# First FFN step right behind the last attention batch, routing work spread around it

## The edit

The last batch has an order of its own (LAST) in which blocks 0 and 1 go through projection, residual, normalisation and, for block 0, routing between the scores and values of that batch. What follows it (END) holds the first two gate/up steps (block 0, block 1), the routing of block 1, the choice for blocks 0 and 1, and the projection of blocks 2 and 3. Their turning, normalisation, routing and shares stand between FFN steps 6 and 28. The projection has two matmuls for each half in place of four: SyncE packs two heads' rows into the 16 rows of every 32 that were padding. FFN weights come in five pieces, the first three (14 tiles) sent earlier than before, in the order of use. Tiles in SBUF and banks in PSUM are laid out anew.

```diff
--- before.py
+++ after.py
...
 
+LAST = [(w.split(".")[0], *map(int, w.split(".")[1:])) for w in """
+    last o.0 o.1 o.2 st.0 st.1 w.0 w.1 y.0 st.2 st.3 pv.0 x1.0 st.4 st.5 n.0 pv.1 y.1 q.0 st.6 st.7 pv.2 a.0 x1.1 st.8
+    st.9 pv.3 n.1 x2.0 st.10 st.11 q.1 r.0 pv.4 a.1
+    """.split()]
+
+END = [(w.split(".")[0], *map(int, w.split(".")[1:])) for w in
+       "last o.0 o.1 o.2 g.0 x2.1 r.1 c.0 c.1 g.1 s.0 s.1 y.2 y.3".split()]
+FIRST = 2
+
+X1_23, N23, Q23, A23, X2_23, R23, C23, P23, SHARES23 = 6, 8, 10, 12, 16, 20, 22, 24, 28
+
...
-        wq = sb("wq", [128, 2, D], F32)
...
+        wq = sb("wq", [128, 2, D], F32, early)
...
+        wdp = [[sb(f"wdp{p}{a}", [128, 2, 128], F32R) for a in range(2) if (p, a) != (1, 1)] for p in range(2)]
...
         owned_in = [sem(f"owned_in{p}") for p in range(NCB)]
         scale_done = sem("scale_done")
-        NWP = 4
-        WP = [(n * NH // NWP, (n + 1) * NH // NWP) for n in range(NWP)]
-        w_in = [sem(f"w_in{n}") for n in range(NWP)]
+
+        WP = [(0, 2), (2, 7), (7, 14), (14, 20), (20, NH)]
...
         def included(now, nxt, turn, kv, end):
 
+            if end and not nxt:
+                return LAST if now else END
             has = {"st": now, "pv": now, "u": nxt, "qb": nxt, "mx": nxt, "qm": nxt, "kv": kv, "last": end, "o": end,
                    **dict.fromkeys(("x3", "q3"), nxt and not now)}
             return [w for w in ORDER if (turn if w == ("vt", 2) else kv if w[0] == "vt" else has[w[0]])]
...
             for m, (a, z) in enumerate(WP):
-                if n < NH and TILES[n] in range(a, z):
+                if n in range(a, z):
                     eng.wait_ge(w_in[m], 16)
+
+        def two_banks(t, n):
+
+            if t >= 2:
+                return [stp[t % 2][:, 0, :], stp[t % 2][:, 1, :]]
+            three = [sbk[0][:, :], sbk[1][:, :], misc[:, :]]
+            return [three[2 * n % 3], three[(2 * n + 1) % 3]]
+
+        def turned_shares(t):
+            return (sbk[t] if t < 2 else stp[t % 2][:, 0, :])[0:E, 0:BLK]
+
+        def logits(t):
+            return (sbk[t] if t < 2 else stp[t % 2][:, 0, :])[0:TM, 0:4 * E]
...
@@ -437,24 +474,24 @@
 
-            sync.wait_ge(qs_done, B)
-            sync.wait_ge(kv_ready, 3 * B)
-            sync.wait_ge(kvin_in[0], 16 * (B // 2 + 1))
-            sync.wait_ge(kvin_in[1], 16 * (B // 2))
-            for n, (a, z) in enumerate(WP):
+            def pack(t):
+
+                sync.wait_ge(norm_step, 4 * 8 * (t + 1))
+                c = slice(t * BLK, t * BLK + BLK)
+                for g in range(G):
+                    sync.dma_start(attn[32 * g + DH:32 * g + 2 * DH, 0:2, c], attn[32 * g:32 * g + DH, 2:4, c]) \
+                        .then_inc(packed[t], 16)
+
+            def load_weights(n):
+                a, z = WP[n]
                 sync.dma_start(wmoe[:, a:z], w_moe[:, a:z]).then_inc(w_in[n], 16)
 
-            sync.wait_ge(st_ready, NC * (B - 1))
-            sync.wait_ge(vt_ready, 3 * B)
-            sync.wait_ge(k_cut, 9 * B)
-            sync.dma_start(resid[:, :, :], x_tr.rearrange("(h p) t -> p h t", p=128)).then_inc(resid_in, 16)
-
-            for t in range(NBLK):
-                sync.wait_ge(ct_done, t + 1)
-                sync.dma_start(shares[:, t * BLK:t * BLK + BLK], shareT[:, t * BLK:t * BLK + BLK]) \
-                    .then_inc(shares_out[t // 2], 16)
+            def send_shares(n):
+                for t in (2 * n, 2 * n + 1):
+                    sync.wait_ge(ct_done, t + 1)
+                    sync.dma_start(shares[:, t * BLK:t * BLK + BLK], shareT[:, t % 2 * BLK:t % 2 * BLK + BLK]) \
+                        .then_inc(shares_out[n], 16)
+                sync.wait_ge(shares_out[n], 32)
 
             def load_owned(n, per):
                 u = NPER * n + per
...
-            sync.wait_ge(x2_cut, NBLK)
-            sync.wait_ge(x2t_ready, NBLK)
-            sync.wait_ge(lg_ready, NBLK)
-            for n in range(NPASS):
-                sync.wait_ge(shares_out[n], 32)
-                for per in range(NPER):
-                    load_owned(n, per)
-                    if n and per == NCB - 1:
-                        send_out(n - 1)
-            send_out(NPASS - 1)
+            pack(0)
+            pack(1)
+
+            sync.wait_ge(qs_done, B)
+            sync.dma_start(resid[:, :, :], x_tr.rearrange("(h p) t -> p h t", p=128)).then_inc(resid_in, 16)
+            for n in range(3):
+                load_weights(n)
+            pack(2)
+
+            sync.wait_ge(kv_ready, 3 * B)
+            sync.wait_ge(kvin_in[0], 16 * (B // 2 + 1))
+            sync.wait_ge(kvin_in[1], 16 * (B // 2))
+            load_weights(3)
+            sync.wait_ge(st_ready, NC * (B - 1))
+            sync.wait_ge(vt_ready, 3 * B)
+            sync.wait_ge(k_cut, 9 * B)
+            load_weights(4)
+            pack(3)
+            send_shares(0)
+
+            sync.wait_ge(st_ready, NC * B)
+            sync.wait_ge(pv_ready, B)
+            for per in range(4):
+                load_owned(0, per)
+            for per in range(4, NPER - 1):
+                load_owned(0, per)
+            send_shares(1)
...
-            over_batches(pe, part)
...
             def project_out(t):
 
+                pe.wait_ge(packed[t], 16 * G)
+                if t == 0:
+
+                    pe.wait_ge(qmax_done, B)
+                    pe.wait_ge(v_done, 4 * B)
+                    pe.wait_ge(small_in, 32)
+                if t == 1:
+                    pe.wait_ge(x1_done, 1)
+                if t >= 2:
+
+                    pe.wait_ge(hid_step, 3 * (t - 2) + 1)
                 for h in range(2):
-                    if t:
-                        pe.wait_ge(res_done, 2 * t - 1 + h)
-                    for j in range(J):
-                        mm = pe.matmul(stp[0][:, h, 0:BLK], wo[:, j, h * 128:h * 128 + 128],
-                                       attn[:, j, t * BLK:t * BLK + BLK], start=(j == 0), stop=(j == J - 1))
+                    for j in range(J // 2):
+                        mm = pe.matmul(two_banks(t, 2 * t)[h][:, 0:BLK], wo[:, j, h * 128:h * 128 + 128],
+                                       attn[:, j, t * BLK:t * BLK + BLK], start=(j == 0), stop=(j == J // 2 - 1))
                     mm.then_inc(y_ready, 1)
 
             def turn_x1(t):
 
                 pe.wait_ge(res_done, 2 * (t + 1))
-                if t:
-                    pe.wait_ge(x1_done, 2 * t)
+                if t == 1:
+                    pe.wait_ge(x1_done, 2)
                 for a in range(4):
...
                         c0 = t * BLK + a * TM
-                        mm = pe.transpose(sbk[a // 2][0:TM, a % 2 * 256 + h * 128:a % 2 * 256 + h * 128 + 128],
+                        mm = pe.transpose(two_banks(t, 2 * t + 1)[a // 2][0:TM, a % 2 * 256 + h * 128:a % 2 * 256 + h * 128 + 128],
                                           resid[:, h, c0:c0 + TM], ident[:, :])
-                mm.then_inc(x1t_ready, 1)
+                    if a % 2:
+                        mm.then_inc(x1t_ready, 1)
...
             def turn_x2(t):
 
                 pe.wait_ge(x2n_done, 4 * (t + 1))
-                if t:
-                    pe.wait_ge(x2T_done, 2 * t)
-                for a in range(4):
-                    for h in range(2):
-                        mm = pe.transpose([obk, misc][h][:, a * TM:a * TM + TM],
-                                          x1nat[:, 4 * t + a, h * 128:h * 128 + 128], ident[0:TM, 0:TM])
-                mm.then_inc(x2t_ready, 1)
...
+                for h in range(2):
+                    for a in range(4):
+                        mm = pe.transpose(two_banks(t, 4 + t)[h][:, a * TM:a * TM + TM],
+                                          x1nat[:, 4 * (t % 2) + a, h * 128:h * 128 + 128], ident[0:TM, 0:TM])
+                    mm.then_inc(x2t_ready, 1)
...
-            project_out(0)
-            project_out(1)
-            turn_x1(0)
-            project_out(2)
-            turn_x1(1)
-            turn_x2(0)
-            project_out(3)
-            turn_x1(2)
-            route(0)
-            turn_x2(1)
-            turn_x1(3)
-            route(1)
-            turn_x2(2)
-            route(2)
-            turn_x2(3)
-            route(3)
-            pe.wait_ge(res_done, 2 * NBLK)
-            pe.wait_ge(x1_done, 2 * NBLK)
-            for t in range(NBLK):
-                turn_shares(t)
-
-            pe.wait_ge(score_done, 2)
-            pe.wait_ge(ct_done, NBLK)
-            pe.wait_ge(x2_cut, NBLK)
+            def gate_up(s):
+                n, k = divmod(s // 2, NH)
+                t = 2 * n + s % 2
+                p = s % 2
+                if s >= 2:
+
+                    pe.wait_ge(hid_step, 3 * (s - 2) + 1)
+
+                if s - p == FIRST:
+                    pe.wait_ge(res_done, 6 + 2 * p)
+                elif s - p == X1_23:
+                    pe.wait_ge(x1_done, 6 + 2 * p)
+                elif s - p == X2_23:
```

(226 more changed lines are left out.)

101 lines of the change are left out of this document (39 added, 62 removed).

## What the kernel has to compute

```python
# T = 32 * 56 = 1792 tokens of width 256; 32 batches with a context of 1500 rows each
# attention: 16 query heads over 4 key/value heads, head width 16, f32 results
x = x + xattn(layernorm(x), ctx, ctx, mask, Wq, Wk, Wv, Wo)     # softmax(QK^T/4 + alibi) V, then @ Wo
# FFN: 32 experts of width 96, the best 6 of each token, and a shared one of width 192
h = layernorm(x)
scores = sigmoid(h @ gate_w)
topk_w, topk_i = top_k(scores, 6)
topk_w = topk_w / (sum(topk_w) + 1e-20)
combine = sum(one_hot(topk_i, 32) * topk_w[..., None], axis=1)
routed = einsum('tef,efd,te->td', silu(h @ wg) * (h @ wu), wd, combine)
shared = (silu(h @ sg) * (h @ su)) @ sd
x = x + routed + shared
```

## Where the time went without the edit

| what | us |
|---|---|
| median of 3 runs | 1261.58 (1257.43 to 1261.98) |
| the profiled execution, its own time | 1260.13 |
| its span in the trace | 1258.2 |
| TensorE busy in the span | 1189.4 (95%) |
| VectorE, ScalarE, GpSimd busy | 849.8, 605.7, 603.5 |
| last batch alone on TensorE begins | 800.6 |
| first matmul of the wo projection begins | 816.36 |
| first gate/up matmul of the FFN begins | 870.71 |

### Its profile

The page is one execution under the profiler, slowest core; times in us unless marked ns, Lnnn a source line. Parts: engine busy times, 40 slices in busy tenths (PEclk is TensorE's granted clock), DMA queues, the critical chain, the costliest instruction groups (busy, mean ns, idle before and its releaser), DMA issues.

```text
span 1258.2 us, 25717 instructions
## 1 busy us (share of the span) xinstructions
PE 1189.4 (95%) x8516; PEld 826.1 (66%) x8516; DVE 849.8 (68%) x1673; ACT 605.7 (48%) x981; POOL 603.5 (48%) x542
## 2 busy tenths in 40 slices
PE   5782999999999999999999999897999999999998
PEld 3341555655555565655556555456899999899997
DVE  7761778878878788877887887457545445544454
ACT  4251666666666666666666666524222222222221
POOL 3261454554544545545455455004555655555554
PEclk9796999999999999999999999996999999999999
DMA  7887554554545455455455454903222314122310
GB/s 208 231 215 179 144 149 130 168 135 130 164 129 167 127 134 162 134 144 156 123 171 133 128 167 129 369 28 70 63 52 58 74 45 102 44 60 50 84 44 30
DMA packets 96509, 158.21 MB, mean 126 GB/s; under 512 B 11482, under 2 KB 80458, under 8 KB 95930
## 3 DMA queue, kind: packets, MB, share of 16 engines
q1 hardware_dynamic: 96370, 157.54, 45.8%
q10 hardware_dynamic: 96, 0.10, 0.0%
HBM read 131.50 MB, written 26.10 MB: 125 GB/s over the span
## 4 chain that ended last, share of the span: by engine, by line
PE 89%; DVE 4%; DMA 3%; SPq 1%; ACT 1%; POOL 1%; issue 1%; POOLq 0%; DVEq 0%; ACTq 0%
PE stp L746 20%; PE sbk L544 14%; PE misc L558 13%; PE obk L523 13%; PE stp L508 11%; PE sbk L732 5%; PE misc L567 4%; PE obk L732 2%; PE misc L732 2%; PE stp L652 2%; DMA k_parts<-kparts 1%; PE sbk L576 1%; PE stp L616 1%; DVE maxp L1159 1%; DMA q_parts<-qparts 1%
## 5 line engine op out<-in xcount | busy, mean ns | idle before, releaser
L1159 DVE TENSOR_REDUCE maxp<-sbk 112x1 f32<-112x512 f32 (+1 forms) x768 | 485.5, 675 | 127.9 <-PE sbk L544 124.8
L796 ACT ACTIVATE probs<-stp 128x896 f32<-128x896 f32 (+1 forms) x384 | 337.7, 915 | 104.2 <-PE stp L508 100.7
L948 POOL TENSOR_TENSOR kres<-kvf,kparts 64x512 f32<-64x512 f32 (+1 forms) x96 | 108.3, 1128 | 384.7 <-ACT kvf L787 384.7
L544 PE MATMUL sbk<-kst,qs 109*112 109x512 bf16 (+1 forms) x768 | 265.6, 386 | 14.8 <-DVE maxp L1159 6.4
L746 PE MATMUL stp<-x2parts,wgup 128*128 128x448 f32 x1224 | 270.0, 369 | 0.7 <-issue 0.7
L746 PEld LDWEIGHTS stp<-x2parts,wgup 128*128 128x128 f32 x1224 | 230.6, 189 | 23.8 <-issue 2.3
L558 PE MATMUL misc<-kvin,wkv 128*128 128x512 f32 (+1 forms) x384 | 200.1, 604 | 10.1 <-DMA wkv<-w_kv 8.7
L508 PE MATMUL stp<-qb,kst 109*128 109x224 bf16 (+1 forms) x1536 | 205.3, 260 | 2.5 <-ACT probs L796 2.5
L508 PEld LDWEIGHTS stp<-qb,kst 109*128 109x128 bf16 (+1 forms) x1536 | 150.9, 101 | 84.5 <-issue 35.2
L916 ACT ACTIVATE silu<-stp 128x448 f32<-128x448 f32 (+1 forms) x104 | 56.7, 546 | 280.2 <-PE stp L746 280.2
L523 PE MATMUL obk<-probs,vaug 128*32 128x224 f32 (+1 forms) x3072 | 190.1, 359 | 0.0
(11 more groups left out here) (110 smaller groups left out, 999.7 us busy)
## 6 DMA issues: line engine op xcount, KB each, us to landing
kvin<-ctx_tr SPq DMA_DIRECT2D x32, 1500.0 KB, 6.3
kst<-k_parts SPq DMA_DIRECT2D x64, 192.0 KB
owned<-shares SPq DMA_DIRECT2D x32, 336.0 KB, 5.5
k_parts<-kparts SPq DMA_DIRECT2D x64, 128.0 KB, 3.1
kst<-k_parts SPq DMA_DIRECT2D x64, 128.0 KB
owned<-shares SPq DMA_DIRECT2D x32, 224.0 KB, 4.8
kst<-k_parts SPq DMA_DIRECT2D x32, 178.5 KB
qst<-q_parts SPq DMA_DIRECT2D x8, 672.0 KB, 9.8
```

The costliest lines, as they stand in the source:

```text
L544: pe.matmul(sbk[u % 2][0:TQ, 0:ks], qs[n][:, q * TQ:q * TQ + TQ], kst[n][:, q // 2, k0:k0 + ks], start=True, stop=True).then_inc(s_ready, 1)
L796: nc.scalar.activation(probs[c % NPROB][0:ks, :].rearrange("k (a n) -> k a n", a=2), stp[c % 2][0:ks, :, 0:448], ACT.Exp).then_inc(exp_don ...
L948: nc.gpsimd.tensor_tensor(kres[:, 0:ts], kvf[n][0:64, 0:ts], kparts[n][:, 0, 0:ts], ALU.subtract).then_inc(k_cut, 1)
L1159: nc.vector.tensor_reduce(maxp[:, q, t:t + 1], sbk[w[1] % 2][0:TQ, 0:THIRD[t][1]], AX_X, ALU.max).then_inc(max_done, 1)
```

## Measured

Faster: a run takes 1.7% less time than it did.

The kernel after takes 1239.05 us (median of 4 runs, 1237.4 to 1240.1) against 1261.48 us (median of 4, 1257.43 to 1261.98) before: a ratio of 0.983, 95% interval 0.9815 to 0.9845, so 20 to 23 us less. The forecast was 1241 us, 1230 to 1253.

What follows compares the result with a forecast made beforehand. The prediction held that TensorE has work but its order leaves it waiting. At best 32 us would go, against losses of 12 to 14 us; it expected 20 us less: 1241 us, 1230 to 1253 in 8 cases of 10.

Steps and rivals of the forecast that it cites:

- Half of the wo matmuls goes for certain, 12.5 us, all on the path: First wo to first gate/up matmul: 64 wo matmuls take 24.9 us, all on the path; halving them saves 12.5 us.
- The last batch will be paced by ScalarE, 5 us above its TensorE work: Last batch: added copies, cuts, square roots and four table loads make ScalarE and chained waits pace it, some 5 us lost.
- Block 1's routing, choice and shares stand nearly bare, 4 us: Behind the last batch: block 1's routing, choice and shares have almost no other work beside them, some 4 us lost.
- Four insertions drain the pipeline for 1 to 1.5 us each, 5 us in all: Among the FFN steps: each of four insertions empties the pipeline for 1 to 1.5 us, 5 us lost in all.
- best case of 32 us: Most that could go: 27 us before the first gate/up matmul, 2 in the last batch, some 3 in first FFN steps.
- three losses: New waits: last batch some 5 us, block 1's work behind it some 4, FFN insertions 5; sum given as 12 to 14.
- 18.88 us at a clock of 0.63: TensorE's work in the second half before the first gate/up matmul; estimated at some 12 to 13 us at 2.4 GHz.
- the first FFN steps: Start of the FFN: ran at a clock of 0.84 while their pipeline filled; some 3 us to be gained.
- The way to a slower kernel: Last batch and FFN: TensorE gaps bring 1.2 GHz for long, losses exceed 32 us, near 1275 us; slower given 0.04.

## Looking back

### Why the prediction was right, and where its steps were not

**The main cause.** The forecast was 1241 us and the kernel took 1239.05. From the last batch on TensorE is busy 96% of the time before (438.9 of 456.9 us), and the change took 12.5 us of matmuls and about 8 us of waits and low clock out of these 457 us. Two causes of like size make the gain. The wo matmuls were halved: with them doubled again in the new order the kernel takes 1250.85 us against 1239.05, 10.9 us of it by the traces counted from the same event. The rest is the order of the work with the loads that go with it, 9.8 us by the traces: with the matmuls doubled the kernel is still at 0.9906 of the kernel before. In that order TensorE's work stands beside the chains over ScalarE and VectorE, so that the last batch has not a single gap (20.86 us busy of 20.86). What the earlier weight pieces and the new layout of the tiles do by themselves was not measured.

**"Half of the wo matmuls goes for certain, 12.5 us, all on the path": nearly right in the new order, wrong by itself.** In the new order it is worth 10.9 us. In the old order the packing, even with the residual loaded early, gave 4.5 to 5.4 us of the 12.5 (ratio 0.9957). The second half of the middle stage is paced by VectorE there, 21.1 us busy of 25, with TensorE's clock at 0.62, and some 2.4 us more went to the last block's packing copies, which landed late behind the weights. With the old order of loads the packing made the kernel 6 us slower (1.0051). The prediction counted both parts together, so its sum held. Measured one by one they do not add up to it: 5 for the packing and 10 to 12 for the order make 15 to 17, not the 21 measured. With the copies in time it would be 17 to 20, by the same estimate, so how far the two parts really depend on each other stays open.

**"The last batch will be paced by ScalarE, 5 us above its TensorE work": wrong, it was 0.** ScalarE is busy 18.37 of 20.86 us there, but the first two table loads (809.3 to 812.1 us) fall beside wo matmuls (808.2 to 811.3 us) and the next two (820.0 to 822.8 us) beside the first gate/up step (820.7 to 823.5 us), work of TensorE that waits for no exponential.

**"Block 1's routing, choice and shares stand nearly bare, 4 us": mechanism right, size 5 to 6.** TensorE idles 2.9 us of the 20.05 behind the last batch. The gate/up step behind the gaps took 4.82 us at 1.2 GHz in place of 2.73, 2.1 more, and the eight matmuls that turn the shares 1.58 us in place of the 0.93 of the run with doubled matmuls, 0.6 more.

**"Four insertions drain the pipeline for 1 to 1.5 us each, 5 us in all": the size was right, the mechanism was not.** TensorE idled 0.3 + 2.7 + 0.9 = 3.9 us between 852 and 960 us, and the step behind the longest gap took 4.18 us against 2.6, 1.6 more. Two of the four insertions (the first turning, the routing) caused nearly none of it. The gap of 2.5 us stands before a gate/up step that has no insertion at all: VectorE normalises blocks 2 and 3 in two consecutive steps, and is late with the hidden tile.

**The sum.** The forecast took a best case of 32 us less losses of 12. Its three losses add up to 14 (5 + 4 + 5), so it stood at the low end of its own range of 12 to 14. Measured they are 0 + 5.6 + 5.5 = 11.1 us, which leaves 20.9; the traces differ by 20.6 from the same event on. The best case is rough as well: 18.88 us at a clock of 0.63 are 11.9 at full clock, not 12 to 13, so 1 us more could go; the first FFN steps, 10.43 us at 0.84, had 1.9 us to give back with their idle time, not 3; and the 1.7 us in which TensorE stood still between the last batch and the first wo matmul were left out. So the closeness of the forecast is in part luck: 5 us too much for the last batch stood against 2 us too little behind it and a total taken 2 us too low.

**What the overlap is worth, by part.** With nothing of blocks 0 and 1 inside the last batch the kernel took 1246.4 us, 6 to 9 us more. With blocks 2 and 3 in one piece before FFN step 4 it took 1249.7 us, 9 us more: that piece lasts 22.0 us and TensorE works for 12.7 of them, at 0.61 of its clock.

**What the prediction missed: half the gain hangs on the order of the loads.** It named the residual's load nowhere. With the residual (1.8 MB) behind three pieces of weights and not ahead of them, the kernel took 1252.1 us, 11 to 15 us more: VectorE waited 14.3 us for it, TensorE 11.5. In the kernel before, the residual landed at 821.7 us and was used at 821.9, while TensorE was at the wo matmuls of the first block until 822.6. The new order wants it at 802.4 us and has it at 802.0, just in time. The Trainium skill ("DMA: Bandwidth & Descriptors", section "Two DMAs through the same engine are not ordered") says that descriptors in one queue of one DMA engine start in order. This case agrees: four packing copies of 56 KB, sent behind 10 MB of weights that were still under way, landed after 13.6 to 14.8 us, at 829.5 to 832.3 us, about when the last of the weights did (831.4), and twelve sent before the weights after 2.2 to 2.9 us.

**The way to a slower kernel** (low clock for a long stretch of the FFN, 1275 us) did not come: the clock was 0.83 over the 20 us behind the last batch and 0.92 between 890 and 912 us, and 1.00 in the stretches between and behind them.

### What to carry to other kernels

Work that one engine is spared shows in full only where that engine has no wait to fall into: measure what paces the stretch without it (here VectorE and one load) before counting it, and try the saving together with an order that leaves that engine no wait. Work of a later stage is best put beside the last, poorly filled piece of the stage before, in short blocks that wait for nothing; and an earlier consumer needs its load moved ahead of the big transfers, or one wait can take half the gain, as it did here.

### What the runs showed of the hardware that I had not expected

Some VectorE instructions on SBUF take longer when a GpSimd instruction is under way. All engines in order of time, the kernel after:

```profile
881.50 1.16 POOL L1148 TENSOR_TENSOR scaled<-silu,owned 128x448 f32<-128x448 f32 x1 [1.16 <-ACT silu L1017]
881.58 1.10 DVE L1207 TENSOR_TENSOR newt<-newt,var 112x4 f32<-112x4 f32 x1
...
888.53 0.16 DVE L1207 TENSOR_TENSOR newt<-newt,var 112x4 f32<-112x4 f32 x1
...
888.97 1.15 POOL L1148 TENSOR_TENSOR scaled<-silu,owned 128x448 f32<-128x448 f32 x1 [1.24 <-ACT silu L1017]
...
889.13 2.50 DVE L1211 TENSOR_SCALAR x1nat<-x1nat,mv,rstd 112x256 f32<-112x256 f32 x4
...
892.22 4.18 PE L808 MATMUL stp<-x2parts,wgup 128*128 128x448 f32 x12 [2.47 <-DVE hid L1373]
```

A product of 4 elements took 1.10 us, until 882.68, where GpSimd's instruction ended at 882.66; the same instruction took 0.16 us at 888.53, when GpSimd was idle. Four normalising operations took 2.50 us beside GpSimd, and 1.38 us at 822.57 without it. The Trainium skill ("SBUF — State Buffer", section "Who interferes with whom") says that the two share a pair of SBUF ports; that a VectorE instruction with two inputs in SBUF or in a 2-port mode contends with GpSimd for it; and that in a 2-port mode whichever issues first holds the pair for its whole instruction while the other waits. The trace agrees: the product with two inputs, started 0.08 us behind GpSimd's, ended 0.02 us after it.

In the kernel before, VectorE paid this in the chain that paces the second half of its middle stage (VectorE and then GpSimd in order of time):

```profile
848.74 3.18 DVE L1083 TENSOR_SCALAR x1nat<-x1nat,mv,rstd 112x256 f32<-112x256 f32 x4
...
849.69 2.07 POOL L994 TENSOR_TENSOR x2parts<-x2T,x2parts 128x896 fp32r<-128x896 f32 x1 [5.59 <-ACT x2parts L873]
```

The four blocks' normalising operations took 1.38, 3.18, 3.18 and 4.05 us there, the last three beside GpSimd's work for another block or on the weights. The last two of these fall in that second half, so 4.5 of its 23.6 us of VectorE work are this wait, an estimate from these rows.

In the kernel after, the cast, the split and the normalisation ahead of TensorE's gap at 892 us took 0.95, 1.60 and 2.50 us beside GpSimd's work, against 0.39, 0.62 and 1.38 elsewhere in the trace. That is 2.7 us more, about the gap of 2.5. The gap came at the same step, 2.47 to 2.50 us long, in all three runs that kept the spreading of blocks 2 and 3 (wo matmuls doubled, nothing within the last batch, residual behind weights). With blocks 2 and 3 in one piece, where GpSimd was idle at that time, both normalisations took 1.38 us. That run changed much else, and none moved the normalisation alone away from GpSimd's work. So it is likely, and not shown, that this wait makes VectorE late there, and what moving it would give is open.
